# Block products of seven for the gated and output products of two gated layers

### What does this kernel compute?

```python
def _L0_attn_ref(x, w_qkv, w_swiglu, w_out):
    ...
    y = jax.nn.sigmoid(q) * (kv_cum / (w_cum + 1e-06))
    uv = y @ w_swiglu.T
    u, g = jnp.split(uv, 2, axis=-1)
    return x + u * jax.nn.silu(g) @ w_out.T

def _L0_ffn_ref(input, SU_ug, SU_dp, Wscale_ug, Wscale_dp, W_up, W_gate, W_down):
    ...
    x = fwht(x * SU_ug) / SCALE
    x_up = x @ W_up.T * (Wscale_ug[:INTER] * SCALE)
    x_gate = x @ W_gate.T * (Wscale_ug[INTER:] * SCALE)
    x = jax.nn.silu(x_gate) * x_up
    x = fwht(x * SU_dp) / SCALE
    x = x @ W_down.T * (Wscale_dp * SCALE)
    return x.reshape(input.shape)
...
x = _layernorm(x + _L0_attn_ref(x, L0_attn_w_qkv, L0_attn_w_swiglu, L0_attn_w_out), axis=-1)
x = _layernorm(x + _L0_xattn_ref(x, ctx_512, L0_xattn_Wq, L0_xattn_Wkv_expand, L0_xattn_Wout), axis=-1)
x = _layernorm(x + _L0_ffn_ref(x, L0_ffn_SU_ug, L0_ffn_SU_dp, L0_ffn_Wscale_ug, L0_ffn_Wscale_dp, L0_ffn_W_up, L0_ffn_W_gate, L0_ffn_W_down), axis=-1)
```

### Which lines change?

- First layer: blocks 0 to 4 plain (before 0 to 3), 5 to 15 by sevens. The plain blocks' order is still all of the first half, then all of the second.
- Third layer: blocks 0 and 1 plain, 2 to 15 by sevens, with the scales folded into the gate activation and the last multiply. Its butterflies stand beside them, two levels after each of the first three sevens, then one.
- Output product of both layers: pairs of output blocks, H blocks 0 to 7 and 8 to 15, and the two halves form the 2x2 by 2x2 product; 7 products of 8 matmuls for each of 2 pairs. Each product is added on VectorE to every residual tile that it belongs to as soon as it is out of TensorE. Sums of tokens (3 of 3200 columns, then 8 of 400) and of weights (4 of 1024 for a pair) are VectorE's, and are written over blocks whose last reader is done.
- The eight `prep_turn` steps (transposes of the context) move from the first layer's sevens into the third layer's output product.
- The weight sum S1 is written over its block, so three buffers are left of four.

```diff
...
-        self.sevens(c, 4, self.weights4(c.pre, "glu", 0), c.XN, [self.ar(21600 + 800 * i, 2, H2) for i in range(4)],
-                    [self.ar(24800 + 1024 * i, 4, 256) for i in range(2)], [c.G[:, i, :] for i in range(2)],
-                    [self.ar(20610 + H2 * i, H2) for i in range(2)])
+        self.sevens(c, range(5, 16), c.XN, [self.ar(21600 + 800 * i, 2, H2) for i in range(4)],
+                    lambda f: [self.ar(24800 + 768 * (f % 2) + 256 * i, 256) for i in range(3)], lambda f: c.G[:, f % 2, :],
+                    lambda f: self.ar(20610 + H2 * (f % 2), H2))
...
-        c.o = self.residual(c, ("o", 0), lambda k, h: c.H[:, k, hs(h)], lambda h: [("glu", 7, 0, h)], 16,
-                            lambda m, k: self.slot(self.load(c.pre, "o", m))[:, 128 * k:128 * k + 128], None, "double")
+        self.out_sevens(c, [(self.ar(21600, 8, H2), slice(0, 8))],
+                        lambda m, i: self.slot(self.load(c.pre, "o", m))[:, 1024 * i:1024 * i + 1024].rearrange("p (k c) -> p k c", k=8))
         return c
...
+    def out_sevens(self, c, parts, block):
+        c.T2_parts, c.T2, c.block = parts, [T2[:, k, :] for T2, ks in parts for k in range(ks.stop - ks.start)], block
+        c.upper, c.lower = ([c.H[:, k:k + 8, hs(h)] for h in range(2)] for k in (8, 0))
+        block_of = {"P1": (0, 0), "P2": (0, 1), "P4": (1, 1), "P6": (0, 0), "P7": (1, 0), "P5": (1, 1), "P3": (0, 1)}
+        c.A = lambda name, p: block(2 * p + block_of[name][0], block_of[name][1])
+        parts = {"P1": ((0, 0), (1, 0), (0, 1), (1, 1)), "P2": ((0, 0),), "P4": ((1, 0),), "P6": ((1, 0), (0, 1), (1, 1)),
+                 "P7": ((1, 0), (1, 1)), "P5": ((0, 1), (1, 1)), "P3": ((0, 1),)}
+        c.parts = lambda name, p: [(2 * p + i, h) for i, h in parts[name]]
...
         c = Sub(2, "L0_ffn_")
         c.B1, c.B2, c.H = self.ar(0, 16, 512), self.ar(24192, 16, 128), self.ar(8192, 16, T)
         c.XS, c.X2, c.XH = self.ar(8192, 4, T), self.ar(11392, 4, T), self.ar(20992, 4, T)
-        self.norm_of(c, c.XH, c.H[:, 0:4, :], c.H[:, 4, :])
-        c.o = self.residual(c, ("o", 2), lambda k, h: c.H[:, k, hs(h)], lambda h: [("fglu", 15, h), ("level", 3, 3)], 16,
-                            lambda m, k: c.B1[:, k, 128 * m:128 * m + 128], None, "down")
+        self.norm_of(c, c.XH, c.H[:, 8:12, :], c.H[:, 12, :])
+        kt = lambda at, n: self.KT[:, at:at + n]
+        TS = [kt(800 * i, 800).rearrange("p (a t) -> p a t", a=2) for i in range(3)]
+        self.sevens(c, range(2, 16), c.XH, [TS[0], TS[1], c.XH[:, 0:2, hs(1)], TS[2]],
+                    lambda f: [kt(2400, 256), kt(2656, 256), self.small[:, 432:688]] if f % 2 else
+                    [self.ar(26240 + 256 * i, 256) for i in range(3)], lambda f: self.small[:, 32:32 + H2],
+                    lambda f: c.H[:, 15, hs(1)] if f < 15 else self.ar(26240, H2))
+        self.out_sevens(c, [(self.ar(24192, 7, H2), slice(0, 7)), (v4(self.small[:, 32:32 + H2], 1), slice(7, 8))],
+                        lambda m, i: c.B1[:, 8 * i:8 * i + 8, 128 * m:128 * m + 128])
         return c
...
-        side = [[total(1, i) for i in range(4)], [("weigh", c, 1), sc("q", 1)], [("gated", c, 1), ("token_sums", c)],
-                ("weight_sums", c, 4), ("weight_sums", c, 5)] + [("prep", 0)]
+        side = [[total(1, i) for i in range(4)], [("weigh", c, 1), sc("q", 1)], [("gated", c, 1), ("token_sums", c), ("last_token_sum", c)],
+                ("weight_sums", c, 5), ("weight_sums", c, 6)] + [("prep", 0)]
         for b in range(1, NB):
-            side += [("prep", b), ("prep_turn", b - 1)]
-        side.append(("prep_turn", NB - 1))
-        yield from beside([("glu", c, g, m, h) for h in range(2) for g in range(2) for m in range(2)] +
-                          [("seven", c, f) for f in range(4, 16)], side)
+            side += [("prep", b)]
+        yield from beside([("glu", c, f // 2, f % 2, h) for h in range(2) for f in range(5)] +
+                          [("seven", c, f) for f in c.fs], side)
+        return (yield from self.out_steps(c, []))
+    def out_steps(self, c, side):
         first, tail = self.norms(c)
-        yield from self.projection(c.o, ([], first))
+        product = lambda name: [("out_seven", c, name, p) for p in range(2)]
+        yield from product("P1")
+        yield "out_token_sums", c
+        yield from beside(product("P2") + product("P4") + product("P6") + product("P7"), [None, None, None] + side)
+        yield from beside(product("P5") + product("P3"), first)
         return tail
 
     def attention(self, c, early):
@@ -890,11 +914,10 @@
         yield "fglu", c, 1, 0
         yield from spread(1)
         levels = [("butterfly", c, q, lev) for q in range(4) for lev in range(4)]
-        rest = [("fglu", c, 0, 1), ("fglu", c, 1, 1)] + [("fglu", c, f, h) for f in range(2, 16) for h in range(2)]
-        yield from beside(rest, [None, None] + levels)
-        first, tail = self.norms(c)
-        yield from self.projection(c.o, ([], first))
-        return tail
+        rest = [("fglu", c, 0, 1), ("fglu", c, 1, 1)] + [("seven", c, f) for f in c.fs]
+        sums = [[("token_sums", c), ("weight_sums", c, 2)], [("last_token_sum", c), ("weight_sums", c, 3)]]
+        yield from beside(rest, sums + [levels[n:n + 2] for n in (0, 2, 4)] + levels[6:])
+        return (yield from self.out_steps(c, [[("prep_turn", b), ("prep_turn", b + 1)] for b in (0, 2, 4, 6)]))
 
...
     def seven(self, c, f):
         p = self.k.load(c.pre, "glu", f // 2)
         A11, A12, A21, A22 = self.k.blocks(c, f)
-        S1, S2, S3, S4 = (c.SW[f % 2][:, i, :] for i in range(4))
+        S2, S3, S4 = c.SW(f)
         T1, T2, T3, T4 = c.TS
         self.wait_ge(self.k.loaded(p))
-        self.wait_ge(self.at("glu", "token_sums", c.n))
+        self.wait_ge(self.at("glu", "T4", c.n))
         self.product(c, f, "P1", A11, c.B11, ("silu", "P1", c.n, f))
         self.wait_ge(self.at("folded", "weights", c.n, f))
         self.product(c, f, "P6", S2, T2, ("glu", "P1+P6", c.n, f))
-        self.product(c, f, "P5", S1, T1, ("silu", "P5", c.n, f))
+        self.product(c, f, "P5", A21, T1, ("silu", "P5", c.n, f))
+        self.wait_ge(self.at("glu", "T3", c.n))
         self.product(c, f, "P7", S3, T3, ("glu", "P1+P6+P7", c.n, f))
         self.product(c, f, "P2", A12, c.B21, ("glu", "up0", c.n, f))
         self.product(c, f, "P3", S4, c.B22, ("glu", "up1", c.n, f))
         self.product(c, f, "P4", A22, T4, ("glu", "gate0", c.n, f))
         if f % 2:
             p.free = "proj", "P4", c.n, f
+    def out_seven(self, c, name, p):
+        B = {"P1": c.lower[0], "P2": c.upper[0], "P4": c.upper[0], "P7": c.lower[1], "P5": c.lower[0], "P3": c.upper[1]}.get(name)
+        A, P = c.A(name, p), self.take(("proj", "out" + name, c.n, p), ("ev", name, c.n, p))
+        if c.n == 0 and name in ("P1", "P4"):
+            self.wait_ge(self.k.loaded(self.k.load(c.pre, "o", 2 * p + (name == "P4"))))
+        if name == "P1":
+            self.wait_ge(self.at("glu", "gated", c.n, 7, 0))
+            if c.n == 2:
+                self.wait_ge(self.at("level", 3, 3))
+        elif name == "P2":
+            self.wait_ge(self.at("glu", "gated", c.n, 15, 0))
+        elif name == "P3":
+            self.wait_ge(self.at("ev", "S4", c.n, p))
+        elif name != "P4":
+            self.wait_ge(self.at("ev", "S2", c.n, p))
+        for k in range(8):
+            if name == "P4":
+                self.wait_ge(self.at("ev", "T4", c.n, k))
+            i = self.e.matmul(P[:, 0:H2], A[:, k, :], c.T2[k] if name == "P6" else B[:, k, :], start=k == 0, stop=k == 7)
+        i.then_inc(*self.of("proj", "out" + name, c.n, p))
+        if c.n == 0 and name in ("P5", "P3"):
+            self.k.load(c.pre, "o", 2 * p + (name == "P5")).free = "proj", "out" + name, c.n, p
 
...
     def seven(self, c, f):
-        gate0, gate1 = c.MIX[f % 2], c.P5[f % 2]
+        gate0, gate1 = c.MIX(f), c.P5(f)
         self.wait_ge(self.at("proj", "P1", c.n, f))
         self.copy(c.H[:, f, hs(0)], self.ps("proj", "P1", c.n, f)[:, 0:H2], "silu", "P1", c.n, f)
         self.wait_ge(self.at("proj", "P5", c.n, f))
-        self.copy(c.P5[f % 2], self.ps("proj", "P5", c.n, f)[:, 0:H2], "silu", "P5", c.n, f)
+        if f - 1 in c.fs:
+            self.wait_ge(self.at("glu", "gated", c.n, f - 1, 1))
+        self.copy(c.P5(f), self.ps("proj", "P5", c.n, f)[:, 0:H2], "silu", "P5", c.n, f)
         self.wait_ge(self.at("folded", "gate1", c.n, f))
-        self.e.activation(gate1, gate1, ACT.Silu).then_inc(*self.of("silu", f // 2, f % 2, 1))
+        scale = self.c["wsg"][:, f:f + 1] if c.n == 2 else 1.0
+        self.e.activation(gate1, gate1, ACT.Silu, scale=scale).then_inc(*self.of("silu", "gated", c.n, f, 1))
         self.wait_ge(self.at("glu", "gate0", c.n, f))
-        self.e.activation(gate0, gate0, ACT.Silu).then_inc(*self.of("silu", f // 2, f % 2, 0))
```

(127 more changed lines are left out.)

### What did one profiled run look like?

How to read it: one execution, slowest core, us unless ns; L and a number is a source line. 1 busy time by engine, 2 the same in 40 slices (tenths; PEclk the granted TensorE clock), 3 DMA queues, 4 the chain that set the end, 5 groups by cost and what they waited for, 6 DMA issues and landing times.

```text
span 2979.3 us, 37386 instructions
## 1 busy us (share of the span) xinstructions
PE 2833.6 (95%) x14508; PEld 1776.9 (60%) x14508; DVE 1423.5 (48%) x2763; ACT 1024.1 (34%) x2974; POOL 615.8 (21%) x590
## 2 busy tenths in 40 slices
PE   8999988999899999999899899999999989999998
PEld 4555554555666665678655455555554555777767
DVE  4542464412755556611236676676546777111115
ACT  2321262100634334322145222233214573444441
POOL 0151020000200000034112222221000030777760
PEclk9999999999889999999999999999999998999999
DMA  4110112100011110168400000101000102896557
GB/s 177 43 57 22 57 44 82 41 32 0 1 39 61 50 54 29 65 218 303 143 18 24 27 15 22 38 27 51 38 22 29 54 23 66 277 326 219 189 177 186
DMA packets 66677, 249.11 MB, mean 84 GB/s; under 512 B 26554, under 2 KB 28602, under 8 KB 53764
## 3 DMA queue, kind: packets, MB, share of 16 engines
q1 hardware_dynamic: 31776, 177.88, 17.6%
q0 software_dynamic: 31344, 65.30, 6.5%
q10 hardware_dynamic: 3380, 3.53, 0.4%
HBM read 274.53 MB, written 42.13 MB: 106 GB/s over the span
## 4 chain that ended last, share of the span: by engine, by line
PE 78%; DVE 11%; ACT 7%; DMA 2%; issue 1%; POOL 1%; SPq 0%; ACTq 0%; POOLq 0%; DVEq 0%
PE P L1055 28%; PE P L1060 12%; PE P L1467 10%; ACT A L1625 4%; PE P L1066 4%; PE P L1353 4%; PE P L1335 4%; PE P L1137 2%; PE P L1138 2%; PE P L1085 2%; PE P L1068 1%; PE P L1326 1%; DVE A L2152 1%; DVE A L2150 1%; DVE A L2151 1%; PE P L1316 1%
## 5 line engine op out<-in xcount | busy, mean ns | idle before, releaser
L1055 PE MATMUL P<-A,W 128*128 128x400 f32 x1392 | 505.6, 503 | 10.0 <-DVE A L1891 5.8
L1527 ACT ACTIVATE A<-P 128x400 f32<-128x400 f32 (+6 forms) x559 | 290.6, 533 | 560.8 <-PE P L1353 170.9
L1055 PEld LDWEIGHTS P<-A,W 128*128 128x128 f32 x1392 | 263.1, 191 | 210.4 <-issue 12.3
L1055 PE MATMUL P<-X,W 128*128 128x400 f32 x816 | 304.9, 510 | 11.4 <-DMA W<-weights 8.6
L2428 DVE TENSOR_TENSOR A<-P,A 128x128 f32<-128x128 f32 (+1 forms) x141 | 44.8, 318 | 457.4 <-ACT A L1791 457.4
L2489 POOL TENSOR_TENSOR A<-A,small 100x1600 f32<-100x1600 f32 x32 | 91.6, 2862 | 807.6 <-DVE small L2016 807.6
L1055 PEld LDWEIGHTS P<-X,W 128*128 128x128 f32 x816 | 154.5, 193 | 129.1 <-issue 15.7
L1625 ACT ACTIVATE A<-A,small 100x100 f32<-100x100 f32 (+1 forms) x640 | 227.4, 366 | 2.2 <-DVE small L2011 2.2
L1066 PE MATMUL P<-C,A 128*128 128x128 f32 (+5 forms) x1511 | 209.0, 261 | 19.4 <-POOL A L2489 7.0
L1066 PEld LDWEIGHTS P<-C,A 128*128 128x128 f32 (+5 forms) x1511 | 168.1, 141 | 68.8 <-issue 37.6
L1702 ACT ACTIVATE A<-P,small 100x361 f32<-100x361 f32 x256 | 142.6, 561 | 140.7 <-DVE small L2161 140.7
(11 more groups left out here) (314 smaller groups left out, 4520.2 us busy)
## 6 DMA issues: line engine op xcount, KB each, us to landing
W<-weights SPq DMA_DIRECT2D x60, 1024.0 KB, 4.8
A<-experts SPq DMA_DIRECT2D x16, 1536.0 KB, 7.0
W<-experts SPq DMA_DIRECT2D x28, 768.0 KB, 5.4
KT<-experts SPq DMA_DIRECT2D x15, 768.0 KB
W<-weights SPq DMA_DIRECT2D x17, 640.0 KB, 3.9
A<-experts SPq DMA_DIRECT2D x14, 768.0 KB, 4.9
A<-outputs SPq DMA_DIRECT2D x12, 768.0 KB
W<-outputs SPq DMA_DIRECT2D x8, 768.0 KB
```

Of the source, the lines that this page charges most:

```text
L1055: self.e.matmul(out, a, b, start=i == 0, stop=False)
L1527: self.e.activation(out, in_, ACT.Copy).then_inc(*self.of(*item))
```

### What were the times without the change?

| | before |
|---|---|
| time, median of 3 runs | 2983.84 us (2983.28 to 2989.01) |
| the profiled execution | 2981.1 us, span 2979.3 us |
| TensorE matmul busy | 2833.6 us, 95% of the span |
| VectorE busy | 1423.5 us, 48% |
| ScalarE busy | 1024.1 us, 34% |
| GpSimd busy | 615.8 us, 21% |
| the chain that ended last | PE 78%, DVE 11%, ACT 7%, DMA 2% |
| mean granted TensorE clock | 0.976 of full speed |

### What happened to the run time?

Run time went down by 1.2%.

| | before | after |
|---|---|---|
| time, median | 2984.53 us (2983.28 to 2989.01, 4 runs) | 2949.81 us (2947.43 to 2952.02, 4 runs) |
| ratio after to before | | 0.988, 95% interval 0.9868 to 0.9892 |
| the profiled execution | 2981.1 us, span 2979.3 us | 2950.96 us, span 2949.1 us |
| TensorE matmul busy | 2833.6 us, 95% | 2801.2 us, 95% |
| VectorE busy | 1423.5 us, 48% | 1535.4 us, 52% |

The kernel is 34.7 us faster.

What follows compares the result with a forecast made beforehand. The prediction took TensorE to bound the kernel where the change acts. Its terms, -39 for fewer matmuls, -6 for the covered wait and +9 for new waits, gave -36 us, so 2948 us, 8 in 10 between 2939 and 2960.

Steps and rivals of the forecast that it cites:

- TensorE's count: First and third layers: 58 fewer matmuls of 0.672 us, all on TensorE's path, -39.0 us.
- The covered wait: First layer, before the second half: a fifth plain block covers the idle 4.67 us and probably most slow start, -6 us.
- VectorE beside the sevens: Third layer: 4.1 us of sums plus 2.4 or 4.9 us of butterflies per seven, against 9.4 us of matmuls; no lasting wait.
- strongest way to the other side: Third layer's sevens: lengthened engine chain loses 3 us or more in each of 14; with longer output waits, about 2990 us.
- The new waits: Each output product: TensorE waits some 3.2 us for the first T4, then may run slowly; 4.5 us per layer, +9 us.
- The 3.7 us for the weight sums of a pair: Output products: VectorE's weight sums, 3.7 us per pair, fit behind P4.

### Why was the prediction right, and where its terms were off?

The prediction was 2948 us with a range of 2939 to 2960; 2949.81 was measured.

**The main cause of the measured outcome is TensorE's count.** The first and the third layer are bound by TensorE, and the change takes 58 matmuls of 0.672 us, 39.0 us, from it. The two layers became 16.1 and 21.4 us shorter in the traces, 37.5 us together. (The eight transposes, 0.33 us of TensorE each, moved from the one to the other, so 2.6 us of the split between them are theirs.) Taking parts back alone shows it: with the third layer's gated part plain the kernel took 2963.94 us and that layer 17.6 us more, against 18.8 us of matmuls; with both output products plain it took 2963.38 us and the two layers 14.6 us more, against 21.5 us of matmuls less some 7 us of waits; with four plain blocks in the first layer, not five, it took 2954.35 us and that layer 5.7 us more. These three make 37.9 us.

**The covered wait.** The prediction said that a fifth plain block hides the idle 4.67 us before the second half and the slow start behind it, 6 us in all. With the fifth block taken away, the idle time is 4.67 us again and the layer 5.7 us longer, though it has two matmuls, 1.3 us, less: 7.0 us were covered. In the kernel before, the slow start was shorter: eight records took 4.46 us and not 2.69, so 6.4 us were covered by that trace. The term was 0.4 to 1 us too small.

**VectorE beside the sevens.** The prediction said that 4.1 us of sums and 2.4 or 4.9 us of butterflies fit beside 9.4 us of matmuls. They do: in 130 us of the third layer's sevens TensorE is busy 129.84. The prediction's strongest way to the other side, 3 us lost in each of 14 sevens, did not happen; the only waits are one of 0.16 us in the fifth seven and one of 0.42 us for the last butterflies, before the output product.

**The new waits.** In each output product TensorE now waits for the first of eight short token sums (T4), which VectorE makes after three long ones (T1 to T3). These waits were put at 3.2 us each plus a slow start, 9 us for both. The mechanism was right: with T3, which is read only later, by P7, moved in VectorE's queue from ahead of the T4 sums to behind the weight sums, the waits fell from 2.27 and 2.49 us to 0.76 and 0.67, the two layers took 5.1 us less, and the kernel 2944.69 us. The size was off. The prediction's own numbers, 2.3 + 10.9 + 0.6 - 10.75, give 3.05 us and not 3.2. In the first layer the four adds of P1 took 2.02 us, not 2.3, and the three long sums 10.33 us between the start of the first and of the T4 group, not 10.9. Only the second wait had a slow start behind it, worth 1.8 us (12.71 us for 32 records, 10.91 at full pace). That is 2.27 + 2.49 + 1.8, about 6.6 us. The 3.7 us for the weight sums of a pair are three of its four sums of 1024 columns (1.22 us each, 4.9 us for four); TensorE had no wait for any of them.

Windows around the second wait, which ends at 637.52 us in the kernel after, show the slow start in the granted clock (a share of the full 2.4 GHz, third column from the end):

```profile
637.50:638.20 0.70, 0.68 (x2) 0.48 (x3) 0.70 (x2) 0.00 (x0) 0.00 (x0) 1.00 0.00 0
638.20:641.60 3.40, 3.40 (x6) 1.69 (x5) 3.40 (x8) 0.00 (x0) 0.00 (x0) 0.50 0.00 0
641.60:645.00 3.40, 3.40 (x11) 1.90 (x10) 0.46 (x2) 0.00 (x0) 0.00 (x0) 1.00 0.00 0
```

After 2.49 us of idle time TensorE starts at full clock, drops to half, 1.2 GHz, 0.7 us later, and is back at 641.60 us. The slow start is no matter of one trace: with the third layer's gated part plain, and with four plain blocks in the first, TensorE idled 2.49 and 2.48 us at the same place and 32 records took 12.66 and 12.71 us, while in the same three traces the 2.27 us of the first layer cost nothing more (128 records in 43.22 or 43.23 us). What tells the two places apart is not shown. The Trainium skill, "TensorE: Matmul & The Clock Gate", Part 1, names two states of this clock, 1.2 and 2.4 GHz, and says that the same kernel measures a different number of slow matmuls from run to run. The trace agrees with the two states. Of the second statement it shows only something near: the idle 4.67 us in the first layer was followed by six records in 3.67 us before the change, and in 4.34 us with the four plain blocks put back, two kernels with one trace each.

**What was not forecast, and the luck in it.** The sum was 36 us. The two changed layers gained 37.5 us, but by the medians the kernel gained only 34.7 us, so 2.8 us went elsewhere. In the profiled executions it was more: the nine layers behind the changed ones, with the same instructions, took 2244.91 us against 2238.45. The two misses have opposite signs, and that the total came within 2 us of the forecast is in part luck. Of the 6.5 us, 4.9 us are longer busy time of TensorE for the same matmuls (2139.46 us against 2134.56). The trace records TensorE at half clock for 131.3 us of that stretch after and for 122.3 us before; by an estimate from these two, 9 us at half clock cost up to 4.5 us. In the four kernels with one part changed the stretch took 2240.11 us (half clock for 119.3 us), 2240.24 (123.9), 2240.86 (127.2) and 2244.65 (131.1): the two longest are the two with the most time at half clock, though the order is not exact. That a shift of the work in time moves the clock's changes is an inference; no experiment isolated it.

### What carries over to other kernels?

Where TensorE has no idle time and full clock, price a block product of seven by its matmuls and test two places: the queue of the engine that makes the sums, at the first product that reads each, and whether there is work ready to cover the start. Order those sums by their first reader: one that is read last, put in front of one that TensorE waits for, cost 5.1 us here. The price of a wait is its idle time plus a slow start that may or may not come: some 2.5 us of idle time cost 1.8 us more in each of three traces, 2.27 us at another place nothing in the same three. A range should hold both.

### What did the runs show of the hardware?

A `scalar_tensor_tensor` on VectorE with both inputs in SBUF, the on-chip memory, takes 0.63 us for 400 columns, and 1.10 us when it starts just behind a GpSimd sum on SBUF. From the third layer's sevens, kernel after, first VectorE's timeline and then GpSimd's:

```profile
588.16 0.57 DVE L1971 TENSOR_TENSOR A<-P,A 128x400 f32<-128x400 f32 x1 [0.73 <-POOL A L2614]
589.86 1.10 DVE L1984 SCALAR_TENSOR_TENSOR A<-A,small 128x400 f32<-128x400 f32 x1 [1.12 <-ACT A L1648]
...
592.15 0.64 DVE L1984 SCALAR_TENSOR_TENSOR A<-A,small 128x400 f32<-128x400 f32 x1 [0.70 <-ACT small L1650]
...
589.12 0.73 POOL L2603 TENSOR_TENSOR A<-W 128x256 f32<-128x256 f32 x1
589.81 0.72 POOL L2604 TENSOR_TENSOR W<-W 128x256 f32<-128x256 f32 x1
590.61 0.94 POOL L2606 TENSOR_TENSOR A<-W 128x256 f32<-128x256 f32 x1
591.63 0.73 POOL L2608 TENSOR_TENSOR A<-W,A 128x256 f32<-128x256 f32 x1
```

VectorE's operation starts 0.05 us behind GpSimd's at 589.81, and takes 0.47 us more than the 0.63 us of the same operation at 608.4 us, where GpSimd rests. In each of the 12 sevens of this layer that have such a GpSimd sum just ahead of it, it takes 1.10 to 1.15 us. In the first layer it is GpSimd that comes second:

```profile
150.36 0.58 DVE L1983 TENSOR_TENSOR A<-A 128x400 f32<-128x400 f32 x1
...
150.42 1.10 POOL L2604 TENSOR_TENSOR W<-W 128x256 f32<-128x256 f32 x1
```

Here VectorE's 0.58 us is as short as without GpSimd, and the sum of 256 columns takes 1.10 us and not 0.72. The Trainium skill, "SBUF — State Buffer", section "SBUF: two separate sides", says that VectorE with two SBUF inputs and GpSimd lock a shared pair of ports for a whole instruction, and the one that starts first wins. The trace agrees on who waits, but the hold ends a little before the recorded end of the instruction: for VectorE's operation at 589.86 us GpSimd's recorded end was 0.67 us away and it took 0.47 us longer, and the one at 592.15 us, with 0.21 us of GpSimd's sum still to go, took 0.64 us, as if alone. Spans on GpSimd are rough. None of this reached TensorE, whose sevens ran with one gap of 0.16 us in the third layer and none in the first.
